# Latent attention with four row products side by side, and one PSUM bank shared by keys, values, the wide inverse and the output

### What does this kernel compute?

```
h = concatenate([context, latents], axis=1)           # 1500 + 56 tokens
q = (latents @ q_w + q_b).reshape(b, 56, 16, 16)      # 16 heads of 16
kv = (h @ kv_w + kv_b).reshape(b, 1556, 16, 16, 2)
attn = einsum('bkhd,bnhd->bhkn', q, k) / 16
attn = where(mask, attn, -inf); attn = softmax(attn)
out = einsum('bhkn,bnhd->bkhd', attn, v) @ out_w + out_b + latents
out = rmsnorm(out); out = gelu(out @ mlp_w1 + mlp_b1) @ mlp_w2 + mlp_b2 + latents
```

### Which lines change?

Four row products are issued in one run, in four row groups of the array and into four banks. The rows get banks 1, 2, 3 and 6, and everything that used banks 0, 1 and 6 for keys, values, the wide inverse and the output now takes turns in bank 0. The counter `kv_mm` is split into `k_mm` and `v_mm`. PE's order becomes

```diff
-        KV, ROW, TURN, LAST, ACC = (0, 1), (2, 3), (4, 5), 6, 7
-        OUT_AT = KC * 2 * L
+        KV, ROW, TURN, ACC = 0, (1, 2, 3, 6), (4, 5), 7
...
-                if not isinstance(n, int) or at >= 2:
-                    wait_apart(pe, passed, row_read, at - 1)
+                if u % 4 == 0 and (not isinstance(n, int) or at > 0):
+                    wait_apart(pe, passed, row_read, at)
                 k, i = divmod(u, 4)
                 on = slice(32 * i, 32 * i + 32)
-                pe.matmul(ps[0:2 * L, ROW[u % 2], 0:TF], q_two[which][on, k].rearrange("p h l -> p (h l)"),
+                pe.matmul(ps[0:2 * L, ROW[i], 0:TF], q_two[which][on, k].rearrange("p h l -> p (h l)"),
                           kt[which][on, k], start=True, stop=True).then_inc(row_mm, 1)
...
             def keys(n, which, m):
+                known = isinstance(n, int)
                 if m == 0:
                     wait_apart(pe, passed, ctx_in[which], loads_of(n, which))
                     wait_apart(pe, passed, lat_in, n + 1)
-                    if not isinstance(n, int) or n > 0:
+                    if not known or n > 0:
                         wait_apart(pe, passed, v_read, 2 * n - 1)
-                elif not isinstance(n, int) or n > 0:
+                elif not known or n > 0:
                     wait_apart(pe, passed, v_read, 2 * n)
+                else:
+                    wait_apart(pe, passed, k_read, 1)
                 for k in range(KC):
-                    mm = pe.matmul(ps[:, KV[m], 0:TF], kv_w[:, k, m * P:(m + 1) * P], context[which][:, k],
+                    mm = pe.matmul(ps[:, KV, 0:TF], kv_w[:, k, m * P:(m + 1) * P], context[which][:, k],
                                    start=(k == 0), stop=(k == KC - 1))
-                mm.then_inc(kv_mm, 1)
+                mm.then_inc(k_mm, 1)
 
             def values(n, which, i):
 
-                wait_apart(pe, passed, k_read, 2 * n + 1 + i)
+                if i == 0 and there(n - 2):
+                    wait_apart(pe, passed, o_done, n)
+                elif i == 0:
+                    wait_apart(pe, passed, k_read, 2 * n + 2)
+                elif there(n + 1):
+                    wait_apart(pe, passed, k_read, 2 * n + 3)
+                else:
+                    wait_apart(pe, passed, v_read, 2 * n + 1)
                 for j in range(2):
                     t = 2 * i + j
                     for k in range(KC):
-                        mm = pe.matmul(ps[0:VT, KV[i], j * E:(j + 1) * E], context[which][:, k, t * VT:(t + 1) * VT],
+                        mm = pe.matmul(ps[0:VT, KV, j * E:(j + 1) * E], context[which][:, k, t * VT:(t + 1) * VT],
                                        kv_w[:, k, E:2 * E], start=(k == 0), stop=(k == KC - 1))
-                mm.then_inc(kv_mm, 1)
+                mm.then_inc(v_mm, 1)
+
+            def outputs():
+
+                wait_apart(pe, passed, o_done, b + 1)
+                wait_apart(pe, passed, y_done, b)
+                if there(b + 2):
+                    wait_apart(pe, passed, k_read, 2 * b + 5)
+                elif there(b + 1):
+                    wait_apart(pe, passed, v_read, 2 * b + 3)
+                for k in range(KC):
+                    for r in range(2):
+                        mm = pe.matmul(ps[0:HALF + L, KV, 0:E], o_two[:, k, r, 0:HALF + L],
+                                       out_w2[:, r, k], start=(k + r == 0), stop=(k + r == 2))
+                mm.then_inc(out_mm, 2)
...
             for s in range(NV):
-                if nxt:
-                    rows(b + 1, 1 - par, 2 * s)
-                    rows(b + 1, 1 - par, 2 * s + 1)
+                if s in (0, 2) and nxt:
+                    for i in range(4):
+                        rows(b + 1, 1 - par, 2 * s + i)
                 if cur:
                     turn(s, 0)
                     turn(s, 1)
-                if s == 2 and par == 0 and prev:
-                    wait_apart(pe, passed, o_done, b + 1)
-                    wait_apart(pe, passed, y_done, b)
-                    for k in range(KC):
-                        for r in range(2):
-                            mm = pe.matmul(ps[0:HALF + L, LAST, OUT_AT:OUT_AT + E], o_two[:, k, r, 0:HALF + L],
-                                           out_w2[:, r, k], start=(k + r == 0), stop=(k + r == 2))
-                    mm.then_inc(out_mm, 2)
+                if s == 3 and par == 0 and prev:
+                    outputs()
                 if s == 0 and nxt:
                     keys(b + 1, 1 - par, 1)
-                if s == 0 and prev:
+                if s == 1 and prev:
                     wait_apart(pe, passed, wide_done, b)
                     wait_apart(pe, passed, o_done, b)
-                    if par == 1:
-                        wait_apart(pe, passed, y_done, b + 1)
+                    if nxt:
+                        wait_apart(pe, passed, k_read, 2 * b + 4)
+                    elif cur:
+                        wait_apart(pe, passed, v_read, 2 * b + 2)
                     for k in range(KC):
-                        mm = pe.matmul(ps[:, LAST, k * 2 * L:(k + 1) * 2 * L],
+                        mm = pe.matmul(ps[:, KV, k * 2 * L:(k + 1) * 2 * L],
                                        inv_wide[:, 4 * k:4 * k + 4].rearrange("p u c -> p (u c)"),
                                        ident[0:2 * L, 0:2 * L], start=True, stop=True)
                     mm.then_inc(wide_mm, 1)
-                if s in (1, 2) and nxt:
-                    values(b + 1, 1 - par, s - 1)
-                if s == 3 and there(b + 2):
+                if s == 2 and there(b + 2):
                     keys(b + 2, par, 0)
                 if s == 0 and prev:
                     weigh(b - 1, 1 - par, NV - 1)
                 if s > 0 and cur:
                     weigh(b, par, s - 1)
+                if s == 1 and nxt:
+                    values(b + 1, 1 - par, 0)
+                if s == 3 and nxt:
+                    if par == 0 and prev:
+                        wait_apart(pe, passed, y_done, b + 2)
+                    values(b + 1, 1 - par, 1)
...
-                if s == 3 and there(b + 2):
+                if s == 2 and there(b + 2):
                     key_rows(b + 2, par, 0)
...
-                if s in (1, 2) and nxt:
-                    i = s - 1
-                    dve.wait_ge(kv_mm, 4 * (b + 1) + 3 + i)
-                    if not known or b > 0:
-                        wait_apart(dve, passed, pv_mm, 4 * b)
-                    dve.tensor_tensor(v[1 - par][:, 2 * i:2 * i + 2, :],
-                                      ps[0:VT, KV[i], :].rearrange("p (t e) -> p t e", t=2),
-                                      v_b[0:VT].unsqueeze(1).to_broadcast([VT, 2, E]), ALU.add).then_inc(v_read, 1)
                 if s == 1 and prev:
                     wait_apart(dve, passed, acc_read, b)
                     wait_apart(dve, passed, wide_mm, b)
                     wait_apart(dve, passed, out_mm, b + par)
                     at = HALF * (1 - par)
                     dve.tensor_tensor(o_two[:, :, :, at:at + L], o_raw[:],
-                                      ps[:, LAST, 0:OUT_AT].rearrange("p (k h l) -> p k h l", k=KC, h=2),
+                                      ps[:, KV, 0:KC * 2 * L].rearrange("p (k h l) -> p k h l", k=KC, h=2),
                                       ALU.mult).then_inc(o_done, 1)
                 if s == 3 and par == 0 and prev:
                     wait_apart(dve, passed, out_mm, b + 2)
                     rows = y_nat[0:HALF + L, bass.ds((b - 2) // 2, 1), :].rearrange("p o e -> p (o e)")
-                    dve.tensor_tensor(rows, ps[0:HALF + L, LAST, OUT_AT:OUT_AT + E], rows, ALU.add).then_inc(y_done, 2)
+                    dve.tensor_tensor(rows, ps[0:HALF + L, KV, 0:E], rows, ALU.add).then_inc(y_done, 2)
+                if s in (1, 3) and nxt:
+                    i = s // 2
+                    dve.wait_ge(v_mm, 2 * (b + 1) + 1 + i)
+                    if not known or b > 0:
+                        wait_apart(dve, passed, pv_mm, 4 * b)
+                    dve.tensor_tensor(v[1 - par][:, 2 * i:2 * i + 2, :],
+                                      ps[0:VT, KV, :].rearrange("p (t e) -> p t e", t=2),
+                                      v_b[0:VT].unsqueeze(1).to_broadcast([VT, 2, E]), ALU.add).then_inc(v_read, 1)
```

More of the change, by code:

```diff
@@ L1834, in last_quarter @@
         mp_in = [sem(f"mp_in{i}") for i in range(2)]
-        lat_in, q_made, kv_mm, k_read, v_read = map(sem, "lat_in q_made kv_mm k_read v_read".split())
+        lat_in, q_made, k_mm, v_mm, k_read, v_read = map(sem, "lat_in q_made k_mm v_mm k_read v_read".split())
         row_mm, row_read, exp_done = map(sem, "row_mm row_read exp_done".split())
@@ L1864, in sp_body @@
             if there(b + 3):
-                wait_apart(sp, passed, kv_mm, 4 * (b + 2))
+                wait_apart(sp, passed, v_mm, 2 * (b + 2))
                 load_context(sp, b + 3, 1 - par)
@@ L1877, in pool_body @@
```

(8 more changed lines are left out.)

### What did one profiled run look like?

One profiled execution on the slowest core, in us unless ns is written; L12 is line 12 of the kernel. 1 busy time (PEld: TensorE's weight loads), 2 busy tenths in 40 slices (PEclk: granted clock), 3 DMA queues, 4 the chain that ended last, 5 costly groups with the idle time before them and its releaser, 6 DMA issues. The chain is left out here.

```text
span 3162.6 us, 58093 instructions
## 1 busy us (share of the span) xinstructions
PE 2824.2 (89%) x18753; PEld 1504.1 (48%) x18753; DVE 1999.5 (63%) x4196; ACT 1410.3 (45%) x3023; POOL 657.5 (21%) x482
## 2 busy tenths in 40 slices
PE   6899999999999999998688887899999979788885
PEld 3344444444444444444244443456666655444443
DVE  5677777777777777777268875344444430178775
ACT  2266666665656665665322321345444443221221
POOL 5222122221222122210033332000000001033331
PEclk8699999999999999999889998899999999899997
DMA  7343343433433343432100000211111110100000
GB/s 218 107 116 98 106 126 113 125 92 113 126 112 99 105 126 112 119 85 58 66 1 1 1 1 1 63 35 28 28 35 28 33 31 9 62 1 6 6 1 12
DMA packets 117273, 205.80 MB, mean 65 GB/s; under 512 B 39765, under 2 KB 84546, under 8 KB 116546
## 3 DMA queue, kind: packets, MB, share of 16 engines
q1 hardware_dynamic: 115010, 198.32, 22.1%
q10 hardware_dynamic: 1920, 2.75, 0.4%
HBM read 156.09 MB, written 44.59 MB: 63 GB/s over the span
## 5 line engine op out<-in xcount | busy, mean ns | idle before, releaser
L614 DVE CUSTOM_DVE_ANT_0 masked<-ps_a,mask 112x750 f32<-112x750 f32 x1024 | 925.7, 936 | 307.3 <-PE ps_a L474 287.1
L574 ACT ACTIVATE probs<-ps_a 128x448 f32<-128x448 f32 (+1 forms) x1536 | 739.7, 543 | 458.2 <-PE ps_a L444 444.6
L474 PE MATMUL ps_a<-ks,q_row 96*112 96x375 bf16 x2048 | 536.0, 344 | 35.0 <-DVE part_max L614 29.1
L444 PE MATMUL ps_a<-q_sc,ks 99*128 99x448 bf16 (+1 forms) x1536 | 439.1, 358 | 16.4 <-issue 10.3
L460 PE MATMUL ps_a<-probs,vp 128*32 128x224 f32 x6144 | 375.0, 360 | 4.2 <-issue 2.2
L474 PEld LDWEIGHTS ps_a<-ks,q_row 96*112 96x112 bf16 x2048 | 218.8, 131 | 313.4 <-DVE part_max L614 165.9
L2055 DVE CUSTOM_DVE_ANT_0 f_masked<-ps_c,f_mp 112x432 f32<-112x432 f32 x256 | 145.5, 605 | 222.9 <-PE ps_c L1907 220.4
L236 POOL CAST k_piece<-kv_t 64x1500 bf16<-64x1500 f32 x32 | 45.6, 1426 | 1014.0 <-ACT kv_t L228 1014.0
L460 PEld LDWEIGHTS ps_a<-probs,vp 128*32 128x32 f32 x6144 | 161.3, 109 | 162.4 <-issue 65.9
L444 PEld LDWEIGHTS ps_a<-q_sc,ks 99*128 99x128 bf16 (+1 forms) x1536 | 128.4, 100 | 213.3 <-ACT probs L574 124.4
L215 PE MATMUL ps_a<-ctx_t,wkv 128*128 128x375 f32 x512 | 197.8, 512 | 19.1 <-DMA ctx_t<-in_ctx_t 8.2
(11 more groups left out here) (283 smaller groups left out, 3971.3 us busy)
## 6 DMA issues: line engine op xcount, KB each, us to landing
ctx_t<-in_ctx_t SPq DMA_DIRECT2D x32, 1500.0 KB, 8.9
ks<-k_scr SPq DMA_DIRECT2D x64, 562.5 KB, 5.2
mask<-in_mask SPq DMA_DIRECT2D x64, 328.1 KB, 5.5
k_scr<-k_piece SPq DMA_DIRECT2D x64, 281.2 KB, 5.1
k_scr<-k_piece SPq DMA_DIRECT2D x64, 187.5 KB, 5.3
f_context<-in_ctx_t SPq DMA_DIRECT2D x32, 375.0 KB, 3.1
k_scr<-k_piece SPq DMA_DIRECT2D x64, 93.8 KB, 3.5
q_row<-q_scr SPq DMA_DIRECT2D x64, 84.0 KB, 4.6
```

Of the source, the lines that this page charges most:

```text
L444: mm = pe.matmul(out, ks[par][:, j, at], q_sc[par][:, j], start=True, stop=not with_mask)
L474: mm = pe.matmul(ps[0:2 * L, bank + i, 0:SC], q_row[which][:, j, h, gp * 2 * L:(gp + 1) * 2 * L], ks[which][0:SROWS, j, at], start=True, s ...
L574: act.activation(probs[t % 2][0:n, i], ps[0:n, k % SCORE_BANKS, 0:PW] .rearrange("p (h n) -> p h n", h=2), ACT.Exp).then_inc(probs_done, 1)
L614: dve.tensor_tensor_reduce(out=masked[:, u % 2], in0=two_banks(bank, 2 * L), in1=in_two(mask[which][:, c * SU:(c + 1) * SU]), scale=1.0, s ...
```

### How fast was the old version?

| | |
|---|---|
| median of 3 runs | 3164.12 us |
| the profiled execution | 3164.56 us |
| its span | 3162.6 us |
| `last_quarter` in it | 2006 to 2596 us |
| one pair of steps in it (R to R, 2300.98 to 2337.08) | 36.10 us |

### What was expected?

The prediction took PE's in-order stream as the bound: wider rows and no key wait, less two stalls, save 4.0 us a pair, 64 us over 16 pairs, giving 3100 us; own range 3086 to 3115, 8-in-10 range 3080 to 3132.

### What happened to the run time?

The kernel now needs 1.5% less time.

The changed kernel takes 3116.61 us (median of 4 runs, 3101.99 to 3121.03) where the kernel before takes 3165.8 in the same comparison: a ratio of 0.9847, 95% interval 0.9825 to 0.987. Four more runs of the same code in e1 gave 3103.58 to 3119.86, ratio 0.9834 (0.9805 to 0.9863). The forecast was 3100, its own range 3086 to 3115, the whole range 3080 to 3132. So the direction held, the whole range held the time, and the median lies 17 us above the forecast, just outside the forecast's own range. The gain is 49 us of the 64 forecast.

What follows compares the result with a forecast made beforehand.

Steps and rivals of the forecast that it cites:

- Part 1, the width: In PE's row products: four issued in one run cost 0.93 us, with two such runs a step for four before.
- R4: PE's time for a run of four row products, start to start: forecast 0.93 us, bounds 0.91 and 1.82.
- the nearest row: Profile evidence for four-wide issue on PE: W puts out four first passes in four column groups together, in 0.30 us.
- 3.07x: The skill's gain for four K = 32 tiles on PE; by it four row products would take about 1.2 us.
- Two by two: Rival: PE runs the four row products in pairs, 1.82 us a run; total 3157 us, chance 0.06.
- Part 2, the key copy: At the next step's first row products: the late start behind ACT's key copy goes, 0.70 us a step.
- Part 3, one bank: Turns in bank 0: PE stalls 0.51 us at V0 each step and 0.56 at V1 every second step.
- The release: In bank 0: PE's next block starts 0.30 us after the end of the reader it waits for.
- The neighbours: Changed block order on PE (W to V, V to R, T to W): unknown cost, allowed 0 to 0.3 us a pair.
- late readers: Rival: DVE's and ACT's copies from bank 0 slip; a further 1 us a step, total 3132 us, chance 0.10.
- slower bank: Rival: PE pays reader and release at every bank 0 handover; 74 us slower, total 3238 us, chance 0.04.
- 16 x 4.0: The forecast gain in the latent attention: 16 pairs of steps, each 32.1 us for 36.1, 64 us in all.

Runs made afterwards that it cites:

- e2: The changed kernel with row products issued two at each of the four stages instead of four at two of them: 3169.68 us, ratio 1.0028 to the kernel before.
- e3: The kernel before with only K0 and V1 exchanged, so the key copy comes earlier, and the counter split: 3150.93 us, ratio 0.9964.
- e4: The changed kernel with the wide inverse and the output put into bank 1, one of the rows' banks: 3086.33 us, ratio 0.9752 to the kernel before.
- e6: The changed kernel with POOL's addition in the MLP held until DVE's first four normalisations are done: 3108.35 us.
- e5: The changed kernel with each context load started only after DVE has read u = 3 of the next step: 3105.58 us.
- e7: The kernel before with POOL's addition in the MLP held until DVE's first four normalisations are done: 3159.24 us beside 3161.66 unedited, ratio 0.9983.
- e8: The changed kernel with the edits of e4, e5 and e6 together: 3085.69 us, ratio 0.9744 to the kernel before.

### Why was the prediction right, and where it was off?

**Part 1, the width: right.** R4 was put at 0.93 and measured 0.92. The reading of W's four column groups as the nearest row held. The estimate from the Trainium skill's 3.07x ("TensorE: Matmul & The Clock Gate"), 1.2 us, was too dear, in part by its base: it took 1.3 times the 0.91 of two products, where a single one of 432 columns costs 0.78 (K0, two products in 1.56) and 1.3 times that is 1.0, an estimate. Measured, four float32 products of 432 columns cost 0.92 where two cost 0.91. e2 shows that nothing else brings the gain in the pairs. Two by two is refuted.

**Part 2, the key copy: the gain right, the reason half wrong.** The 0.70 a step were counted as the wait for ACT. e3 takes that wait away alone and gets 0.61 to 0.71 a pair, not 1.4: in every second step the gap stayed, at the loop's back edge, though the profile had put ACT's name to it. In the changed kernel that gap is gone too, with V1 ahead of the back edge, as that part of the prediction said in passing; so the sum was not hurt.

**Part 3, one bank: both stalls at their places, sizes off in opposite directions.** Forecast 0.51 at V0 and 0.56 at V1; measured, from the end of W's 0.52 to the start of V, 0.35 (2287.86 to 2288.73) and 0.67 (2297.07 to 2298.26). The release was put at 0.30 for both, from a block with two waits behind each other; V0's only wait is 0.15 behind the multiplication's end. The neighbours, left out of the sum with 0 to 0.3 a pair as their bound, cost more: W starts 1.56 behind K1 (1.46 was counted), 0.91 behind T (0.81), 1.83 behind O (1.74), and V0 and V1 last 1.88 and 1.91 (1.83). Together they are 0.6 a pair, and the two stalls, 0.2 shorter than forecast, hide a part of it. Two of these could be read from the trace before: a K with a W behind it stood at 1.56 in the prediction's own list, and in the last steps a T at 2581.91 has its W at 2582.82. A pair came out at 32.52 for 32.1: 0.4 x 16 = 6 us of the missing 15. No wait stood in front of K0, and e4 confirms that PE paid both stalls nearly in full, since they went with no other coming: 1.27 a pair, where the two come to 0.35 twice and 0.67, 1.37. The late readers and the slower bank did not come. DVE and ACT had the time.

**The step that failed is the sum over the ends.** It counted "16 x 4.0", with a gain about 1 us less in the first step and below 1 in the last. The loop has 14 pairs; the ends did otherwise, in both directions.

- The first two steps gained 6.65 us, not 3. TensorE's clock was back at full 4 us behind the first R (2013.17 to 2017.2), where before it took 10.6 (2010.43 to 2021.0), and so the first V0 took 1.95 us where it had taken 3.75. e2 and e3 have as short a first step (13.25 and 12.75 us), so it goes with the order and not with the width; why the clock returns sooner is open. This was luck, and it hid some 3 us of the misses.
- At the exit of the loop DVE's stall, nearly hidden before, came onto PE's path and grew by 1.0 to 1.2 us, since a context load, moved by the change, is in flight there. The prediction had named the moved load and asked only whether the keys would wait for it, not what else was queued there. With the half clock behind it the step is 5.4 us over its like in the loop, in both profiles of this kernel; 0.25 was lost there before.
- In the MLP, which the prediction left out as unchanged code, a race by tenths of a microsecond costs 8 us when lost. It was lost in the profiled execution.

So the median of 3116.61 was inside the whole range with help: the pairs fell 6 us short, the exit 5, the first steps gave 3 back. With the race always won (e6) the kernel takes 3104 to 3110, 4 to 10 us above the forecast. By their times three of its eight unedited runs (3119.7 to 3121) lost the race, but only one of them has a profile, and the unchanged layers ahead scatter by as much as the race costs. Whether the changed kernel loses it more often than the kernel before is not settled by so few runs.

### What carries over to other kernels?

Four float32 products with a contraction of 32, in four row groups and four banks, cost here what two cost (0.92 and 0.91 us). Banks for them were found by letting blocks whose results are read within a few microseconds share one; such blocks must be kept apart by the reader's delay plus 0.15 to 0.4 us of release. Put the short-lived results into banks that stand idle between two bursts, rather than into the bank that is always taken: that was worth 1.27 us a pair here. When a kernel's runs fall into groups, look for two instructions in its profiles that swap places by tenths of a microsecond, and order them; and compare the layers that you did not touch, since more than half of the distance between two profiles lay there.

### What did the runs show of the hardware that was not expected?

- DVE's tensor_scalar between two SBUF tiles, 0.35 us alone, took 8.89 when it started 0.25 us into a POOL tensor_tensor of 8.99 us; started 0.21 us ahead of it, it was not touched.
- At the loop's exit DVE stands still 2.4 us with no data transfer in flight (e5, e7, e8 and before), and 3.1 to 3.7 with a context load in flight. The trace of the changed kernel shows one packet of 8 KB on an instruction queue in that gap, 1.6 us after DVE stopped, and a second at 2501.4, when DVE worked again; before, the packet comes 0.6 us after DVE stopped. The Trainium skill ("Runtime: NRT & Kernel Launch", Instruction fetch mechanics) says that a jump to code outside the loaded window waits for a fetch of it by a transfer of its own, which fits; no row names the packet's purpose. That it comes later beside another transfer is what these profiles add.
- A wait of PE of 2.33 us was followed by 6.8 us at the half granted clock, so that a wait of 2 cost 3 more. The stretch at half clock was 6.8, 3.4 or 0 us in the profiles here, and two waits of 1.07 us were followed by 3.4 (e5) and by none (e8).
- W in its four column groups starts 0.1 us later behind T, K1 or O than a full-array block does.
